# The last attention block and FFN of a two-layer network, with the tokens split into two halves and the late half's attention steps set between the early half's FFN units

**Profiler page.** How to read it: one execution, slowest core, us unless ns; L and a number is a source line. 1 busy time by engine, 2 the same in 40 slices (tenths; PEclk the granted TensorE clock), 3 DMA queues, 4 the chain that set the end, 5 groups by cost and what they waited for, 6 DMA issues and landing times.

```text
span 812.4 us, 13619 instructions
## 1 busy us (share of the span) xinstructions
PE 681.9 (84%) x4935; PEld 505.3 (62%) x4935; DVE 491.7 (61%) x855; ACT 346.6 (43%) x667; POOL 375.2 (46%) x390
## 2 busy tenths in 40 slices
PE   2668999999999999999998972959995265899997
PEld 1546777767777777677776751649994154555554
DVE  5636878888788788887888467003332344444544
ACT  1236756766667666676674220203331111322221
POOL 4356676676766766767665173760002771000000
PEclk9969999999999999999999995759998578689999
DMA  9700000000000000000000041125753110001110
GB/s 275 223 1 2 2 1 1 2 1 2 2 1 2 1 1 2 1 2 2 1 2 1 1 130 33 40 77 166 218 147 81 49 39 4 0 21 31 38 29 26
DMA packets 55767, 33.61 MB, mean 41 GB/s; under 512 B 13825, under 2 KB 54264, under 8 KB 55578
## 3 DMA queue, kind: packets, MB, share of 16 engines
q1 hardware_dynamic: 51722, 28.53, 12.4%
q0 software_dynamic: 2048, 3.28, 1.5%
q10 hardware_dynamic: 1936, 0.99, 0.5%
HBM read 25.83 MB, written 7.86 MB: 41 GB/s over the span
## 4 chain that ended last, share of the span: by engine, by line
PE 66%; POOL 10%; ACT 8%; DVE 7%; issue 6%; DMA 2%; SPq 1%; POOLq 0%; DVEq 0%; ACTq 0%
PE PS L713 11%; PE PS L698 10%; PE PS L611 8%; PE PS L867 4%; PE PS L970 4%; ACT pT L1110 4%; PE PS L646 3%; PE PS L957 3%; PE PS L691 3%; PE PS L960 3%; PE PS L877 3%; POOL oT L545 3%; POOL slots_in L535 3%; PE PS L663 3%; ACT v_cur L1119 2%
## 5 line engine op out<-in xcount | busy, mean ns | idle before, releaser
L1363 DVE TENSOR_REDUCE negm<-PS 128x1 bf16<-128x768 f32 x128 | 116.4, 952 | 28.8 <-PE PS L663 28.8
L611 PEld LDWEIGHTS PS<-w_qkv,actT 128*128 128x128 f32 x896 | 108.5, 197 | 24.1 <-issue 24.1
L611 PE MATMUL PS<-w_qkv,actT 128*128 128x128 f32 x896 | 120.5, 288 | 2.9 <-DVE actT L1318 2.9
L465 POOL TENSOR_TENSOR rk<-ssm,neg_half 128x8 f32<-128x8 f32 x64 | 106.1, 1658 | 5.3
L698 PE MATMUL PS<-kqT 64*128 64x256 f32 x768 | 99.5, 379 | 0.0
L713 PE MATMUL PS<-pT,v_cur 128*64 128x256 f32 x768 | 89.9, 383 | 0.6 <-issue 0.6
L1108 ACT ACTIVATE pT<-PS,mask_bias 128x512 f32<-128x512 f32 x128 | 80.8, 684 | 16.4 <-PE PS L698 16.4
L1110 ACT ACTIVATE pT<-PS 128x512 f32<-128x512 f32 x64 | 34.7, 594 | 108.3 <-PE PS L698 108.3
L698 PEld LDWEIGHTS PS<-kqT 64*128 64x128 f32 x768 | 74.3, 190 | 9.6
L463 POOL TENSOR_SCALAR ssm<-ss 128x8 f32<-128x8 f32 x64 | 16.2, 253 | 127.9 <-DVE ss L1353 125.2
L545 POOL DMA_INDIRECT oT<-slots_out,dest_out x32 | 33.0, 1032 | 87.5 <-DMA slots_out<-actT 78.4
(11 more groups left out here) (229 smaller groups left out, 1214.8 us busy)
## 6 DMA issues: line engine op xcount, KB each, us to landing
slots_in<-zero_row SPq DMA_DIRECT2D x1, 2560.0 KB, 11.3
w_qkv<-slots_in SPq DMA_DIRECT2D x32, 80.0 KB, 2.2
slots_out<-actT SPq DMA_DIRECT2D x32, 80.0 KB, 2.0
w_g<-in_L_ffn_wg SPq DMA_DIRECT2D x16, 128.0 KB, 3.0
w_u<-in_L_ffn_wu SPq DMA_DIRECT2D x16, 128.0 KB, 3.2
oT<-in_L_ffn_wg SPq DMA_DIRECT2D x16, 128.0 KB, 2.4
oT<-in_L_ffn_wu SPq DMA_DIRECT2D x16, 128.0 KB, 2.4
pT<-in_L_ffn_wd SPq DMA_DIRECT2D x16, 128.0 KB, 2.9
```

The costliest lines, as they stand in the source:

```text
L465: link(g.tensor_tensor(rk[:, 8 * j:8 * j + 8], ssm[:, 8 * j:8 * j + 8], neg_half[:, 0:8], ALU.pow))
L611: last = t.matmul(PS[:, bank, i * P:(i + 1) * P], actT[:, m // HP, tile_i * P:(tile_i + 1) * P], w_qkv[:, a, cols], start=True, stop=True)
L1363: v_.tensor_reduce(negm[:, i, h:h + 1], PS[:, M_BANK + 2 * h:M_BANK + 2 * h + 2, 0:NKEY // 2], AX.XY, ALU.max, negate=True).then_inc(m_rea ...
```

**Starting point.**

| stretch, us | what runs | PE busy | DVE busy | POOL busy | granted clock |
|---|---|---|---|---|---|
| 600 to 620 | last experts of layer 0 | 19.82 of 20 | 7.55 | 0.00 | 1.00 |
| 620 to 640 | gathers | 0.06 | 4.26 | 13.17 | 0.58 |
| 640 to 660 | gathers, attention | 12.55 | 8.34 | 15.72 | 0.65 |
| 660 to 680 | gathers, attention | 10.56 | 11.15 | 9.92 | 0.78 |
| 680 to 700 | attention, router, top 8 | 14.70 | 11.04 | 1.85 | 0.80 |
| 700 to 720 | top 8, first FFN units | 17.57 | 6.17 | 0.00 | 0.74 |
| 740 to 760 | FFN units | 20.00 | 9.96 | 0.00 | 1.00 |
| 780 to 812 | FFN units, stores | 26.59 of 32 | 15.52 | 0.00 | 0.98 |

**Task.**

```python
# layer 0 FFN, last step: 4 expert outputs per token, weighted by gates
contrib = gathered * (flat_g * keep)[:, None]
x = x + shared + zeros.at[tok].add(contrib)
# layer 1 cross-attention (4 batches, 256 queries, 512 keys, width 128)
q  = layernorm(x)
qp = relu(q @ Wq + bq);  kp = relu(ctx @ Wk + bk);  vp = relu(ctx @ Wv + bv)
logits = relu(qp @ kp.T) / sqrt(128) + mask
x  = x + relu(logits @ vp)
# layer 1 FFN: 32 experts of width 64, every token through every expert
h = layernorm(x)
aff = sigmoid(h @ Wr + br);  top_v, top_i = top_k(aff, 8)
w_full = scatter(top_v / sum(top_v))                       # tokens x 32
shared = (silu(h @ Wg_s + bg_s) * (h @ Wu_s + bu_s)) @ Wd_s + bd_s
down_e = (silu(h @ Wg[e] + bg[e]) * (h @ Wu[e] + bu[e])) @ Wd[e] + bd[e]
out = x + shared + sum_e w_full[:, e] * down_e
```

**Patch.** The tokens are worked in two halves. Batches 0 and 1 go first through attention, router and top 8, and then through all 17 units of the FFN (shared, 16 pairs); batches 2 and 3 follow with another 17. The attention, router and top 8 steps of batches 2 and 3 are set between the units of the early half (`v == 2` to `v == 17`), on every engine. For these two batches GpSimd does the layer norm's last step and the addition of the mask. Gate, up and spread have one PSUM bank each instead of two. Within a unit the down products come ahead of the spread. Each pair has its own place in SBUF, so all 16 pairs are loaded at once behind the last store of layer 0. The loops are unrolled.

```diff
+            for j in range(PR):
+                load_pair(j)
...
+            for i in range(XT * K0):
+                gather(i // K0, i % K0)
+                if i == 10:
+                    ln_pow(1, 0)
+                if i == 18:
+                    ln_pow(1, 1)
+                if i == 27:
+                    ln_pow(2, 0)
+                if i == 30:
+                    ln_pow(2, 1)
+            ln_pow(1, 2)
+            layernorm(1, 2)
+            add_mask(2)
+            ln_pow(1, 3)
+            layernorm(1, 3)
+            ln_pow(2, 2)
+            layernorm(2, 2)
+            add_mask(3)
+            ln_pow(2, 3)
+            layernorm(2, 3)
...
+            def turn_weights(h):
+
+                tiles = range(HALF * h, HALF * (h + 1))
+                pe.wait_ge(w_tok_ready, h + 1)
+                pe.wait_ge(qp_ready, 2 * h + 2)
+                for i in tiles:
+                    last = t.transpose(PS[0:E2 + 1, 4, (i % HALF) * P:(i % HALF + 1) * P], w_tok[:, i, :], ident[:, :])
+                last.then_inc(wT_filled, 1)
+                pe.wait_ge(split_ready, h + 1)
...
+            def up1(v):
...
+                if v:
+                    pe.wait_ge(f_silu, v)
+                t.matmul(PS[0:rows, 0, :], w_gate, cols, start=True, stop=True).then_inc(f_filled, 1)
+                if u == 1:
+                    pe.wait_ge(f_h, v)
+                elif v:
+                    pe.wait_ge(f_gated, n_gated(v - 1))
+                t.matmul(PS[0:rows, 1, :], w_up, cols, start=True, stop=True).then_inc(f_filled, 1)
...
+            for v in range(2 * UNITS):
+                up1(v)
+                if v:
+                    down1(v - 1)
+                if v == 0:
+                    turn_weights(0)
+                if v == 2:
+                    turn1(2)
+                if v == 3:
+                    queries1(2)
+                if v == 4:
+                    scores1(2)
+                if v == 6:
+                    weigh1(2)
+                    turn1(3)
+                if v == 7:
+                    queries1(3)
+                if v == 8:
+                    scores1(3)
+                if v == 9:
+                    turn2(2)
+                if v == 10:
+                    route1(2)
+                if v == 11:
+                    weigh1(3)
+                if v == 13:
+                    turn2(3)
+                if v == 14:
+                    route1(3)
+                if v == UNITS:
+                    turn_weights(1)
+                if v % UNITS == 1:
+                    biases(v // UNITS)
+                if v % UNITS:
+                    spread(v)
+            down1(2 * UNITS - 1)
...
+            combine_tile(4)
+            layernorm(2, 1)
+            logits(0)
+            logits(1)
+            combine_tile(5)
+            stats(1, 2)
+            for _ in choose(0):
+                pass
+
+            chosen = choose(1)
+            for v in range(2 * UNITS):
+                gated(v)
+                if v == 1:
+                    combine_tile(6)
+                if v == 2:
+                    combine_tile(7)
+                    stats(1, 3)
+                if v == 6:
+                    attended1(2)
+                    stats(2, 2)
+                if v == 10:
+                    logits(2)
+                if v == 11:
+                    attended1(3)
+                    stats(2, 3)
+                if v == 14:
+                    logits(3)
+                if 15 <= v <= 17:
+                    for _ in range(2 if v < 17 else 1):
+                        next(chosen)
+                if UNITS + 1 <= v <= UNITS + 4:
+                    finish(0, v - UNITS - 1)
```

More of the change, by code:

```diff
@@ L185, in build @@
         ctx_n = oT[:, :, :].rearrange("p n s -> p (n s)")[:, 0:CT * D].rearrange("p (t d) -> p t d", t=CT)
-        f_w = [w_g[r][:, :].rearrange("d (a e i) -> d a e i", a=2, e=2) for r in range(4)]
-        f_wd = [w_u[r][:, 0:D] for r in range(4)]
+        f_w = [w_g[r][:, :].rearrange("d (a e i) -> d a e i", a=2, e=2) for r in range(PR)]
+        f_wd = [w_u[r][:, 0:D] for r in range(PR)]
+        UNITS = PR + 1
+        HALF = XT // 2
+        B1_BANK = (7, 3, 7, 7)
         w_tok = sb("w_tok", [P, XT, E2 + 1])
@@ L258, in build @@
         f_filled, f_silu, f_h, f_acc = sem("f_filled"), sem("f_silu"), sem("f_h"), sem("f_acc")
-        f_slot = [sem(f"f_slot{r}") for r in range(4)]
+        f_spread = sem("f_spread")
         out_ready, out_stored = sem("out_ready"), sem("out_stored")
@@ L896, in queries1, with scores1 @@
                 pe.wait_ge(ln_evac[1], b + 1)
+                t.matmul(PS[:, 4, S:2 * S], w_kqv1[:, 0, :], hT[:, b * S:(b + 1) * S], start=True, stop=True) \
+                    .then_inc(qp_filled, 1)
+            def scores1(b):
+                pe.wait_ge(qp_ready, b + 1)
+                if b:
+                    pe.wait_ge(s2_relu, 2 * b)
+                for c in range(2):
+                    for kt in range(2):
+                        col = b * SC + (2 * c + kt) * P
+                        last = t.matmul(PS[:, 5 + c, kt * S:(kt + 1) * S], kpT[:, col:col + P],
+                                        qpT[:, b * S:(b + 1) * S], start=True, stop=True)
+                    last.then_inc(s2_filled, 1)
@@ new lines, in weigh1 @@
+            def weigh1(b):
+                pe.wait_ge(s2_masked, 2 * b + 2)
+                if b > 1:
+                    pe.wait_ge(logits_ready, b)
+                for qt in range(QT):
+                    for kt in range(CTB):
+                        last = t.matmul(PS[:, B1_BANK[b], qt * D:(qt + 1) * D], lg[b % 2][:, kt, qt * P:(qt + 1) * P],
+                                        vp[:, b * CTB + kt, :], start=(kt == 0), stop=(kt == CTB - 1))
+                last.then_inc(o2_filled, 1)
@@ L897, in queries1, with turn1 @@
+            def turn1(b):
+                pe.wait_ge(ln_norm[1], QT * (b + 1))
                 if b:
                     pe.wait_ge(qp_ready, b)
[L899 to L921, removed]
+                for i in range(QT):
+                    last = t.transpose(PS[:, 4, i * P:(i + 1) * P], h_tok[:, QT * b + i, :], ident[:, :])
@@ L923, in route1, with turn2 @@
+                last.then_inc(ln_T[1], 1)
+            def turn2(b):
+                pe.wait_ge(ln_norm[2], QT * (b + 1))
+                for i in range(QT):
+                    last = t.transpose(PS[:, B1_BANK[b], (QT + i) * P:(QT + i + 1) * P], h_tok[:, QT * b + i, :], ident[:, :])
+                last.then_inc(ln_T[2], 1)
             def route1(b):
@@ L926, in route1 @@
                 pe.wait_ge(ln_evac[2], b + 1)
-                for i in range(QT * b, QT * (b + 1)):
-                    last = t.matmul(PS[:, 3, i * E2:(i + 1) * E2], hT[:, i * P:(i + 1) * P],
+                for i in range(QT):
+                    last = t.matmul(PS[:, B1_BANK[b], i * E2:(i + 1) * E2], hT[:, (QT * b + i) * P:(QT * b + i + 1) * P],
                                     w_r1[:, :], start=True, stop=True)
                 last.then_inc(r1_filled, 1)
[L932 to L964, removed]
@@ L966, in down1 @@
-            def down1(v, half, w, rows, first=False):
+            def turn_weights(h):
[6 more added lines that the diff above has]
+                pe.wait_ge(split_ready, h + 1)
+                pe.wait_ge(s2_relu, 4 * h + 4)
+                split_ps = PS[:, 5, :].bitcast(bf16)
+                for i in tiles:
+                    last = t.transpose(split_ps[0:96, (i % HALF) * P:(i % HALF + 1) * P],
+                                       split[:, i, :, :].rearrange("p s e -> p (s e)"), ident_b[:, :])
+                last.then_inc(wT_filled, 1)
@@ new lines, in up1 @@
+            def up1(v):
+                h, u = divmod(v, UNITS)
+                cols = hT[:, h * 512:(h + 1) * 512]
+                if u == 0:
+                    rows, w_gate, w_up = I2, w_sh1[:, 0, :], w_sh1[:, 1, :]
+                    pe.wait_ge(ln_evac[2], 2 * h + 2)
+                else:
+                    rows = P
+                    w_gate, w_up = (f_w[u - 1][:, a, :, :].rearrange("d e i -> d (e i)") for a in range(2))
+                    pe.wait_ge(w_slot[u - 1], NE // RING * 48 + 48)
+                if v:
[6 more added lines that the diff above has]
+                t.matmul(PS[0:rows, 1, :], w_up, cols, start=True, stop=True).then_inc(f_filled, 1)
@@ L968, in down1 @@
+            def down1(v):
+                h, u = divmod(v, UNITS)
+                rows, w = (I2, w_shd1[:, :]) if u == 0 else (P, f_wd[u - 1])
                 pe.wait_ge(f_h, v + 1)
                 for q in range(4):
-                    last = t.matmul(PS[:, 6 + half, q * D:(q + 1) * D], f_hT[half][0:rows, q * P:(q + 1) * P], w,
-                                    start=(first and q == 0), stop=True, skip_group_check=True)
+                    last = t.matmul(PS[:, 3 + 3 * h, q * D:(q + 1) * D], f_hT[v % 2][0:rows, q * P:(q + 1) * P], w,
```

(179 more changed lines are left out.)

177 lines of the change are left out of this document (60 added, 117 removed).

**Forecast.** Gathers bound 623 to 671 us, TensorE from about 710. Third gate at 683 plus 3.5, 31 units of 90 us, late-half work and stalls end the last spread near 796.5; plus 6.3, about 803. Predicted 804 us, range 798 to 811.

**Outcome.** Run time went down by 1.8%.

The kernel after took 800.2 us (median of four runs, 799.14 to 800.3) against 813.42 us for the kernel before in the same comparison: a ratio of 0.9823, 95% interval 0.9806 to 0.9841. The profiled executions have spans of 798.4 and 812.4 us, 14.0 us apart, and the rest of the accounts goes by these.

A forecast was written before the change was run, and what follows sets the result against it.

The forecast's parts named there:

- When the units start: FFN start after 16 gathers: second unit's up product at 680 us, third unit's gate at 683, plus 3.5 at lower clock.
- The unit: TensorE's steady FFN work: 31 remaining units of pairs at 2.91 us each, 90 us in all.
- The late half's steps on TensorE: Attention share, router and transposes of batches 2 and 3 add about 10.5 us to TensorE at the full clock.
- Crowding on VectorE: VectorE's crowded slots among the units stall TensorE for 1.5 us.
- The table loads around the late exponential: Two ScalarE table loads around the late half's exponential stall TensorE for 0.7 us.
- Unit 17: Late half's shared unit 2.6 us, turning weights and bias products 2, stall at the second choice of experts 2.2.
- The end: After the last spread, near 796.5 us, the last product and the stores take 6.3 us.
- The single banks: One PSUM bank each costs nothing: SiLU, VectorE's steps and next use leave 0.8 us or more of 2.9.
- The weights loaded beside the gathers: 3.1 MB of weights loaded during the gathers may delay the early gathers by 1 to 2 us.
- The way to no gain: Early units take 3.6 us, not 2.9, through smaller slack or dropped clock: about 815 us; within 0.3% 0.09, slower 0.09.

**Why the prediction was right.**

The prediction said 804 us with a range of 798 to 811; measured were 800.2 against 813.4 for the kernel before. A unit is TensorE's work on one pair of experts and one half of the tokens: a gate, an up and a spread product, and the down products of the unit before. Units are numbered from 0, the late half begins with unit 17, and the third gate is the gate product of unit 2. **The main cause of the gain is that TensorE no longer waits for batches 2 and 3: their attention and router run between the FFN units of batches 0 and 1.** With these steps put back ahead of all units, and everything else of the change kept, the kernel took 817.65 us, 1.0044 of the kernel before against 0.9823. The first pair's gate product begins at 686.97 us in the kernel after; it began at 710.03 before, and at 714.57 with the steps put back. That this serial form comes out above the kernel before has a reason in the traces: its late half starts only behind the early one. TensorE's first transposes of batch 2 began at 678.34 us in it and at 663.73 in the kernel before.

A second, smaller cause is not in the name of the change: SiLU starts when the gate product is done, no longer after the spread. That alone, in the kernel before, gave 810.52 us (0.9953 of it) and took 3.8 us off the span, about 2.2 of them from the units that had been longer and 1.1 from the end. If the two add up, the halves with the late steps hidden are worth the other 10 of the 14 us between the spans of 812.4 and 798.4. The kernel after with the old release was not run, so this split is an estimate from these two numbers; what the halving alone gives or costs no run separates.

The steps one by one:

- **When the units start.** The units wait for sixteen gathers, two batches and half a top 8. Predicted was 683 us for the third gate, plus 3.5 us at the lower clock level, 686.5 in all; measured 686.97. The sum held, but two errors in it cancel: the up product ahead of the third gate was put at 680 us and began at 682.61, and from there it took 4.4 us to the third gate, not 6.5. So that it came within 0.5 us is in part luck. The pair's gate and up products took 2.02 and 1.91 us at 680.8 and 682.6 us and 1.02 us from 686.97 on, which are the levels of 1.2 and 2.4 GHz; TensorE had worked without a gap since 680.3 us.
- **The unit, the term that was mis-sized.** Predicted were 31 units at 2.91 us, 90 us; measured 31 at 2.83, 87.7 us. The 2.91 was the mean of the kernel before, where units took 2.99 and 2.83 us in turn, because in every second one the down product's weights could not be loaded before VectorE had delivered; with SiLU released by the gate product alone all of them took 2.83. The prediction itself counted 0.8 us of slack there in the new unit and should have dropped the longer ones. The slack was read rightly: VectorE's product ends at 753.84 us, the down product that reads it begins at 754.60, its first weight load at 754.18.
- **The late half's steps on TensorE.** Predicted 10.5 us, measured 9.5 (by how much the twelve steps lengthen the units that they stand in).
- **Crowding on VectorE.** Predicted 1.5 us of stalls, measured none before the late top 8. With norm and mask of the late half put back from GpSimd to VectorE, some 4 us more of work there, the stretch from the third gate to unit 17 took 52.84 us, and 52.84 in the kernel after.
- **The table loads around the late exponential.** Predicted 0.7; TensorE stood for 0.59 us, and unit 15 was 0.75 us longer than a plain one. ScalarE's timeline of the kernel after:

```profile
731.11 0.69 ACT L1289 ACTIVATE w_qkv<-PS,vec 128x512 f32<-128x512 f32 x1 [0.69 <-PE PS L994]
731.81 1.28 ACT L1271 ACT_TABLE_LOAD   x1
734.37 0.31 ACT L1271 ACTIVATE pT<-pT 128x128 f32<-128x128 f32 x1 [1.27 <-DVE pT L1648]
734.70 1.28 ACT L1289 ACT_TABLE_LOAD   x1
735.99 0.69 ACT L1289 ACTIVATE w_qkv<-PS,vec 128x512 f32<-128x512 f32 x1
```

  The first load ends at 733.09 us, within a wait for VectorE, and costs nothing; the second, 1.28 us, is ahead of a SiLU that TensorE needs, and the slack covers part of it. The Trainium skill, page "ScalarE: Activation LUTs", section "What ACT_TABLE_LOAD costs", has 1.28 us for the load, as here, and about 1.38 us more for a drain at each switch. The rows show no such gap: the exponential ends at 734.68, the load starts at 734.70 and SiLU at 735.99, so the measured 1.28 us decides.
- **Unit 17.** The shared expert's unit for the late half, with the turning of the late half's weights and, in the next unit, its bias products. Predicted 6.8 us with 2.2 us of stall for the top 8; measured 7.4, with a stall of 2.05.
- **The end.** Predicted 6.3 us after the last spread, measured 5.9.
- **The single banks.** Predicted to cost nothing, and so it was: 2.83 us a unit with one bank each, and 2.83 with two in the kernel before with the same release. The Trainium skill, page "Perfetto Trace Analysis", section "Matmuls", advises to rotate independent groups of products through different banks, so that one is emptied while the next is computed. Here a bank is emptied while the other products of the unit run, 1.97 us of them between two gate products, and TensorE's rows of a steady unit show no wait for it.
- **The weights loaded beside the gathers.** One to two us of delay was feared; DMA's share from 620 to 640 us rose to 0.67, and yet the second tile's sum on VectorE began at 635.11 us against 634.88 before, 0.2 us later, and that of the fourth tile, the last that the early half needs, at 647.04 against 646.56, 0.5 us later.
- **The way to no gain**, early units of 3.6 us for want of slack or by a dropping clock, and 815 us, did not come about: from 700 to 720 us TensorE was busy for all 20 us at a granted clock of 1.00.

From the third gate to the last spread the prediction's terms made about 110 us, measured were 105.5: 2.3 by the unit, 1.5 by the stalls that did not come, 1.0 by the late steps, 0.6 the other way at unit 17. Together with 0.4 at the end, and 0.5 the other way at the third gate, that is the 4 us between 804 and 800.

That the late steps are set wide has a value of its own. With them one unit apart, or two in one unit, the kernel took 803.68 us, 0.9894 of before instead of 0.9823: TensorE stood for 0.48, 1.74 and 2.19 us before transposes whose input VectorE and GpSimd had not finished. Between the last weighing product of batch 3, which ends at 717.45 us there, and the transposes at 722.46 lie VectorE's product of the unit, the residual sum, the statistics, the root and the norm, 5.0 us on two engines, and one unit of 2.83 does not cover that.

**What to carry to other kernels.**

Where a latency-bound stage stands ahead of a stage that fills TensorE, split the data and set the second part's steps between the units of the first: each step then costs little more than its time on TensorE (here 9.5 us for twelve steps, and waits of 0.59 and 2.05 us). Set consecutive steps as many units apart as the other engines need between them, and read that from the serial form's timeline. Let a consumer go at the product it reads, not at the last one of its group: counting the gate product by itself was worth about 3.8 us in an otherwise unchanged kernel. That it also made the slack that the inserted steps then used is likely, but no run with the steps and the old release shows it.

**What the runs showed of the hardware.**

- GpSimd takes twice VectorE's time for the mask addition. From the costliest groups of the kernel after, and then of the run with the mask on VectorE (count, busy us, mean ns):

```profile
L553 POOL TENSOR_SCALAR h_tok<-x_tok,mv,rstd 128x128 f32<-128x128 f32 x8 | 6.4, 804 | 0.4
L560 POOL TENSOR_TENSOR actT<-actT,ff0T 128x512 f32<-128x512 f32 x4 | 5.0, 1270 | 22.7 <-ACT actT L1265 22.7
```

```profile
L1629 DVE TENSOR_TENSOR actT<-actT,ff0T 128x512 f32<-128x512 f32 x8 | 5.2, 683 | 6.6 <-ACT actT L1259 6.6
L1332 DVE TENSOR_SCALAR h_tok<-x_tok,mv,rstd 128x128 f32<-128x128 f32 x16 | 4.8, 342 | 6.7 <-POOL rstd L497 6.7
```

  1,270 against 683 ns for 128 x 512 elements is 1.9 times, 804 against 342 ns for the norm's last step 2.4 times. The Trainium skill, page "GPSIMD Engine Reference", section "Elementwise — side-by-side cycle accounting", has 1.96 times for an addition of 2,048 elements a row; the trace agrees. Off the path it costs nothing that the runs show: the spans are 798.4 us with these steps on GpSimd and 798.8 on VectorE.
- A weight load that can't run under the product before it costs its unit 0.16 us, although no row of the products shows an idle time; it is seen only in the weight loads' rows. In the kernel before, VectorE delivered at 746.03 us, 0.22 us after the spread had begun; the load followed at 746.08, and the unit took 2.99 us instead of 2.83.
- TensorE's granted clock rose to full speed within the attention ahead of the units, too, not only in the units. In the kernel after it was 0.53 from 655 to 658 us, in which TensorE worked without a gap, and 1.00 from 658 to 662, so that the 32 weighing products of two batches took 3.73 us; from 666 to 672 us, with waits between the products, it was 0.50 again.
